# A graph network's edge loop: the second of two fetched tiles moves within the superblock

### What is the reference?

```python
# layer 0: h[src], h[dst] and an edge value go through W1, relu, W2
x = jnp.concatenate([h[src], h[dst], e], axis=1)
m = jax.nn.relu(x @ W1 + b1) @ W2 + b2
h_new = jax.ops.segment_sum(m, dst, num_segments=h.shape[0])
...
# layer 1: message of an edge, summed by destination
msg = jax.nn.relu(x[src] + edge_attr @ We + be)
aggr = jax.ops.segment_sum(msg, dst, num_segments=x.shape[0])
...
# layers 2 and 3 repeat a weighted segment sum 3 and 10 times
msgs = norm[:, None] * x[row]
x = jax.ops.segment_sum(msgs, col, num_segments=n)
```

### What does the change do?

`gather` and `select` each handle one tile of the two. On TensorE the second tile of superblock i+1 is fetched right behind the segment sums of superblock i, and the first tile of i+2 stays at the end of superblock i. On VectorE the first tile of i+1 is selected where both were; the second is selected behind the addition to `aggT`, and the source one-hot for i+2 follows it. Within a selection the reduction now follows its own multiplication at once.

```diff
@@ -810,15 +810,14 @@
                 d.tensor_tensor(SOH[:, 0:n], codes[:, b, GT - n:GT].unsqueeze(2).to_broadcast([P, n, SLICES, P]),
                                 qtab.unsqueeze(1).unsqueeze(3).to_broadcast([P, n, SLICES, P]), ALU.is_equal).then_inc(r.soh, 1)
 
-            def select(r, i, h, b):
-
-                for z, tile in enumerate(TILES[b]):
-                    v.wait_ge(r.y, fetched(h, b) + z + 1)
-                    d.scalar_tensor_tensor(psY[z], iota[:, 0:SLICES].unsqueeze(2).to_broadcast([P, SLICES, F]), hiS[:, tile - 8 + GT, ds(i, 1)], psY[z],
-                                           ALU.is_equal, ALU.mult).then_inc(r.sel, 1)
-                for z, tile in enumerate(TILES[b]):
-                    v.wait_ge(r.sel, 2 * fetched(h, b) + z + 1)
-                    d.tensor_reduce(G[:, b, tile, 0:F], psY[z].rearrange("p r f -> p f r"), AX, ALU.add).then_inc(r.sel, 1)
+            def select(r, i, h, b, z):
+
+                tile = TILES[b][z]
+                v.wait_ge(r.y, fetched(h, b) + z + 1)
+                d.scalar_tensor_tensor(psY[z], iota[:, 0:SLICES].unsqueeze(2).to_broadcast([P, SLICES, F]), hiS[:, tile - 8 + GT, ds(i, 1)], psY[z],
+                                       ALU.is_equal, ALU.mult).then_inc(r.sel, 1)
+                v.wait_ge(r.sel, 2 * fetched(h, b) + 2 * z + 1)
+                d.tensor_reduce(G[:, b, tile, 0:F], psY[z].rearrange("p r f -> p f r"), AX, ALU.add).then_inc(r.sel, 1)
 
             def pair_low(k, kh, b):
 
@@ -864,11 +863,13 @@
                 if k is not None:
                     pair_outer(k, kh, b)
                 if more:
-                    select(r, i + 1, hn, bn)
+                    select(r, i + 1, hn, bn, 0)
                 v.wait_ge(r.seg[b], h + 1 + 1)
                 v.wait_ge(r.agg[bn], hn + 1)
                 cols = aggT[0:F + 1, ds(base, SPAN)]
                 d.tensor_tensor(cols, psSeg[0:F + 1, 64 * b:64 * b + SPAN], cols, ALU.add).then_inc(r.agg[b], 1)
+                if more:
+                    select(r, i + 1, hn, bn, 1)
                 if exists(r, i + 2):
                     source_one_hot(r, h + 1, b)
 
@@ -881,7 +882,8 @@
                 v.wait_ge(s.hi_c, 1)
                 one_hots(R[0], 0, 0, 0)
                 source_one_hot(R[0], 0, 0)
-                select(R[0], 0, 0, 0)
+                for z in range(2):
+                    select(R[0], 0, 0, 0, z)
                 source_one_hot(R[0], 0, 1)
                 edge_loop(v, 0, superblock, None, after)
 
@@ -997,7 +999,8 @@
             def ordered1():
                 one_hots(R[1], 0, 0, 0)
                 source_one_hot(R[1], 0, 0)
-                select(R[1], 0, 0, 0)
+                for z in range(2):
+                    select(R[1], 0, 0, 0, z)
                 source_one_hot(R[1], 0, 1)
                 edge_loop(v, 1, superblock)
             by_order(v, lambda: general(R[1]), ordered1)
@@ -1463,14 +1466,13 @@
                         last = t.matmul(psPre[:, 2 * P * j:2 * P * j + 2 * P], EAT[:, b, P * j:P * j + P], WEBD, start=True, stop=True)
                 last.then_inc(r.pre[b], 1)
 
-            def gather(r, i, b):
+            def gather(r, i, g):
 
                 pe.wait_ge(r.soh, i + 1 + 1)
-                for g in range(len(TILES[b])):
-                    for a_ in range(SLICES):
-                        for z in range(PARTS):
-                            last = t.matmul(psY[g], SOH[:, g, a_, :], X[:, a_, z, :, :], start=a_ == z == 0, stop=a_ == SLICES - 1 and z == PARTS - 1)
-                    last.then_inc(r.y, 1)
+                for a_ in range(SLICES):
+                    for z in range(PARTS):
+                        last = t.matmul(psY[g], SOH[:, g, a_, :], X[:, a_, z, :, :], start=a_ == z == 0, stop=a_ == SLICES - 1 and z == PARTS - 1)
+                last.then_inc(r.y, 1)
 
             def superblock(r, i, h, b, k, kh, q, mb, qh, more):
                 hn, bn = following(h, b)
@@ -1484,6 +1486,8 @@
                     last = t.matmul(psSeg[0:F + 1, 64 * b:64 * b + SPAN], G[:, b, j, 0:F + 1], OH[:, b, j, 0:SPAN],
                                     start=j == 0, stop=j == 7)
                 last.then_inc(r.seg[b], 1)
+                if exists(r, i + 1):
+                    gather(r, i + 1, 1)
                 if more:
                     products(r, hn, bn)
                 if k is not None:
@@ -1496,7 +1500,7 @@
                                             outer[:, b, TPW * w + j, :].rearrange("p (c j) -> p c j", j=WIN), start=j == 0, stop=j == TPW - 1)
                     last.then_inc(s.pair_t[b], 1)
                 if exists(r, i + 2):
-                    gather(r, i + 2, b)
+                    gather(r, i + 2, 0)
 
             def after(i):
 
@@ -1524,7 +1528,8 @@
                 products(R[layer], 0, 0)
                 pe.wait_ge(s.tab, 5 * layer + 5)
                 gather(R[layer], 0, 0)
-                gather(R[layer], 1, 1)
+                gather(R[layer], 0, 1)
+                gather(R[layer], 1, 0)
                 edge_loop(pe, layer, superblock, None, None if layer else after)
                 pe.wait_ge(R[layer].agg[0], NSB // 2 + 1 + 1)
                 pe.wait_ge(R[layer].agg[1], NSB // 2 + 1)
```

### What does the profiler show before the change?

The page is one execution under the profiler, slowest core; times in us unless marked ns, Lnnn a source line. Parts: engine busy times, 40 slices in busy tenths (PEclk is TensorE's granted clock), DMA queues, the critical chain, the costliest instruction groups (busy, mean ns, idle before and its releaser), DMA issues.

```text
span 2739.5 us, 59857 instructions
## 1 busy us (share of the span) xinstructions
PE 2613.8 (95%) x18663; PEld 1740.3 (64%) x18663; DVE 1797.2 (66%) x3704; ACT 420.8 (15%) x1074; POOL 1158.5 (42%) x1229
## 2 busy tenths in 40 slices
PE   6899999999999599999999999499999999999998
PEld 5688888888888488888888887333333333333333
DVE  4688888888888599999999997486531111111114
ACT  2122222222222111111111111100110000000001
POOL 4466666666666277777777776000000000000000
PEclk9999999999999799999999999599999999999999
DMA  4222222222222333333333332099999999999997
GB/s 114 48 60 59 61 59 60 60 59 61 60 59 59 62 78 78 77 77 78 77 93 78 78 78 65 1 341 366 324 340 349 353 349 350 350 352 356 347 353 265
DMA packets 376594, 447.30 MB, mean 163 GB/s; under 512 B 154575, under 2 KB 193589, under 8 KB 373290
## 3 DMA queue, kind: packets, MB, share of 16 engines
q1 hardware_dynamic: 323834, 376.76, 42.3%
q0 software_dynamic: 38784, 39.79, 7.8%
q10 hardware_dynamic: 13920, 30.00, 3.0%
HBM read 416.03 MB, written 30.36 MB: 163 GB/s over the span
## 4 chain that ended last, share of the span: by engine, by line
PE 93%; DVE 3%; DMA 2%; ACT 1%; issue 1%; SPq 0%; POOL 0%; DVEq 0%; POOLq 0%; ACTq 0%
PE bank L1472 31%; PE bank L1652 30%; PE bank L1495 11%; PE bank L1484 7%; PE bank L1459 4%; PE bank L1463 3%; PE bank L1625 2%; PE bank L1448 2%; PE bank L1656 1%; DMA arena<-in_edge_weight 1%; DMA arena<-d_w 0%; PE bank L1606 0%; PE bank L1601 0%; ACT arena L1388 0%; PE bank L1588 0%
## 5 line engine op out<-in xcount | busy, mean ns | idle before, releaser
L1652 PE MATMUL bank<-arena 128*64 128x512 f32 (+1 forms) x4368 | 891.4, 543 | 36.0 <-DVE arena L1062 33.3
L1472 PE MATMUL bank<-arena 128*128 128x320 bf16 x6090 | 881.2, 301 | 7.4 <-DVE arena L810 7.4
L1472 PEld LDWEIGHTS bank<-arena 128*128 128x128 bf16 x6090 | 597.9, 98 | 249.4 <-DVE arena L810 8.9
L646 POOL DMA_INDIRECT arena<-d_p,arena x606 | 573.2, 946 | 301.2 <-issue 242.4
L646 POOL DMA_INDIRECT arena<-d_t,arena x606 | 571.8, 944 | 235.4 <-issue 194.3
L1652 PEld LDWEIGHTS bank<-arena 128*64 128x64 f32 x4368 | 316.3, 136 | 522.9 <-issue 465.0
L1107 DVE TENSOR_TENSOR arena<-bank,arena 128x256 f32<-128x256 f32 (+1 forms) x70 | 27.9, 398 | 572.5 <-PE bank L1625 572.4
L1495 PE MATMUL bank<-arena 128*128 128x150 f32 x2352 | 335.4, 290 | 0.0
L1495 PEld LDWEIGHTS bank<-arena 128*128 128x128 f32 x2352 | 319.7, 189 | 5.3
L817 DVE SCALAR_TENSOR_TENSOR bank<-arena,bank 128x320 f32<-128x320 f32 x404 | 222.8, 552 | 145.2 <-PE bank L1472 145.1
L810 DVE TENSOR_TENSOR arena<-arena,bank 128x1280 bf16<-128x1280 f32 x203 | 299.5, 1475 | 0.0
(11 more groups left out here) (200 smaller groups left out, 1594.9 us busy)
## 6 DMA issues: line engine op xcount, KB each, us to landing
arena<-d_w SPq DMA_DIRECT2D x312, 1024.0 KB, 8.7
arena<-d_code SPq DMA_DIRECT2D x203, 128.0 KB, 3.1
d_w<-arena ACTq DMA_DIRECT2D x24, 1024.0 KB
arena<-in_edge_attr SPq DMA_DIRECT2D x101, 128.0 KB
arena<-d_p,arena POOLq DMA_INDIRECT x606
arena<-d_t,arena POOLq DMA_INDIRECT x606
arena<-d_rec SPq DMA_DIRECT2D x588, 4.0 KB
arena<-d_q SPq DMA_DIRECT2D x202, 11.8 KB
```

The lines of the kernel that those rows point to most:

```text
L646: g.indirect_dma_start(G[:, b, j, 0:F], None, table, bass.IndirectOffsetOnAxis(ap=idx[:, b, j:j + 1], axis=0)).then_inc(r.g[b], 16)
L1472: last = t.matmul(psY[g], SOH[:, g, a_, :], X[:, a_, z, :, :], start=a_ == z == 0, stop=a_ == SLICES - 1 and z == PARTS - 1)
L1652: last = t.matmul(banks[t_ % 4][F * (n % 2):F * (n % 2) + F, 0:w_], old[:, n, :], right, start=n < 2, stop=False)
```

### What were the times without the change?

| what | value |
|---|---|
| time, median of three runs | 2739.72 us (2739.4 to 2741.28) |
| the profiled execution: time, span | 2741.31 us, 2739.5 us |
| busy in the span: TensorE, VectorE, ScalarE, GpSimd | 2613.8, 1797.2, 420.8, 1158.5 us |
| edge loop of layer 0, 100 to 900 us: TensorE busy, VectorE busy, granted clock | 795.21 us, 699.75 us, 1.00 |
| edge loop of layer 1, 1050 to 1700 us: TensorE busy, VectorE busy, granted clock | 650.00 us, 604.48 us, 1.00 |
| layer 0, TensorE starts in one superblock: segment sums, products, weight matrix, fetch, next transposes, next segment sums | 605.66, 606.77, 607.76, 609.31, 613.46, 613.89 us |
| layer 0, VectorE starts: source one-hot, addition of the message halves, end of the next one-hots' second instruction | 607.02, 609.58, 610.93 us |
| layer 1, TensorE starts: segment sums, products, weight matrix, fetch, next segment sums | 1404.44, 1405.36, 1406.30, 1407.85, 1411.99 us |

### What was predicted before the run?

TensorE's own work, 7.55 us per superblock in layer 1 and 8.23 in layer 0, was taken as the bound before. Rings 0.75 and 0.65 us longer, over 196 superblocks, add about 138 us: 2878 us, range 2845 to 2908.

### Faster or slower?

Run time went up by 4.9%.

The changed kernel takes 2874.1 us (median of 8 runs, 2871.39 to 2876.69), the kernel before on the same chip 2741.26 us (8 runs): a ratio of 1.0486, 95% interval 1.0475 to 1.0498, or 132.8 us more.

What follows compares the result with a forecast made beforehand.

Steps and rivals of the forecast that it cites:

- TensorE sets the pace before, and the change can only reorder: Both edge loops: TensorE hardly idles, 7.55 us per superblock in layer 1, 8.23 in layer 0; no matmul is taken away.
- The ring of layer 1: Layer 1, segment sums through second tile's fetch to next segment sums: 8.3 us against 7.55 of TensorE's work, 0.75 more.
- The ring of layer 0: Layer 0, the same path with transposes (0.43 us) before segment sums: about 8.9 us against 8.23, 0.65 more.
- 196 superblocks, 138 us: Both edge loops: the 196 superblocks that also build the weight matrix give about 138 us of loss.
- VectorE has idle time before the second selection: VectorE in the edge loops: it idles before the second selection, so its part was claimed to add nothing.
- On the other side: Ring closes within TensorE's work; layer 0 gains 0.19 us in each of 101 superblocks: 2720 us; chance of faster 0.03.
- The later layers stayed as they are: Layers after the two edge loops: claimed to stay as they are, with no change in time.
- the granted clock in the loops: Both edge loops: the granted clock was claimed to hold at 1.00.

### Why was the prediction right?

The prediction was 2878 us, between 2845 and 2908; measured were 2874.1 us against 2741.26 before. **The main cause is a ring of dependences that the change closes through the second tile's fetch.** Before, both tiles of the next superblock were fetched a superblock ahead, and TensorE's own work (7.555 us per superblock in layer 1, 8.198 in layer 0) set the pace. After, the segment sums of one superblock must run before the fetch, then fetch, selection, source one-hot, message addition and relu follow one another, and only then can the next segment sums run: 8.31 us in layer 1's trace. With that fetch moved one TensorE stage later (0.95 us in layer 1) the kernel took 3076.8 us; with half of the source one-hot taken out of the ring it took 2789.2 us. In the loops the instructions, their durations and the granted clock (1.00) were the same.

- *TensorE sets the pace before, and the change can only reorder.* Right. Before, TensorE shows no idle time in 650 us of layer 1; after, 43.8 us of idle time in a stretch as long. The Trainium skill, Perfetto Trace Analysis, section Identifying the Most-Contended Engine, holds matmul busy time to be a poor measure of nearness to TensorE's peak and advises the share of peak arithmetic and the share of time in weight loads. This trace agrees as to busy time and weight loads: in layer 1 the pace falls by 10.3% (7.555 to 8.424 us a step), the busy share only from 100% to 93.3%, the weight loads' share from 82.7% to 72.6% (537.26 of 650 us, then 471.92 of 650).
- *The ring of layer 1 is 8.3 us.* Right for one step of two: 8.31. The terms: 0.94, 2.40, 1.00, 2.56, 1.36 and 0.05 us measured, against 0.92, 2.39, 1.04, 2.56, 1.36 and 0.05. The other step is 8.52: the segment sums then start 0.24 us behind the relu's end (1504.15 to 1504.39) and not 0.05. This was not in the sum; it makes the mean loss 0.87 per step where 0.75 was said.
- *The ring of layer 0 is 8.9 us.* Too long: the mean step is 8.640. Its own terms gave less than was written: 0.92, 2.24, 0.15, 1.04 and 2.56, then 1.35 to the end of the one-hots, 0.05 and 0.43 make 8.74. The rest is mostly the one-hots, which end 1.21 to 1.23 us after the start of the message addition, where 1.35 was read in one superblock; before, the closing copy took 0.29 us in about half of the superblocks, after always 0.16 to 0.17. It is this branch that binds: in all 95 steps the transposes start 0.04 to 0.06 us behind that copy. The loss is 0.44 per step where 0.65 was said.
- *196 superblocks, 138 us.* That the total came so close (133.7 us between the spans) is in part luck, for the misses cancel: layer 0 lost 42.0 us in 95 steps, about 20 less than forecast, and layer 1 83.4 in 96, about 11 more. The first four steps, which were not counted, cost 11.4 us, as VectorE waited 14.1 us for fetches there and 2.6 before; about 3 of the 11.4 are an estimate of what a lower granted clock (0.55 to 0.61 in three fetches) adds. All else gave back 3.1.
- *VectorE has idle time before the second selection, so its part of the change adds nothing.* Only half right. VectorE's order alone, with TensorE's fetch left as it was, took 2842.3 us: it closes a ring of its own, from the segment sums over the addition, the selection and the one-hot to the next fetch (8.15 us in layer 1). Inside the full change it helps, for with TensorE's order alone, where the longer selection stands in the ring, the kernel took 2948.6 us. The two losses, 101.8 and 208.2 us, do not add to the 132.8 of both.
- *On the other side: the ring closes within TensorE's own work, layer 0 gains 0.19 us per superblock, and 2720 us come out.* It did not. How near that lies was seen where the one-hot was built in two halves: in layer 1's superblocks that stand outside a loop, the step was 7.56 us again, and the gain in layer 0 was there too, 7.96 us in every second step against a mean of 8.198 before.

The later layers stayed as they are (1034.5 us before and 1034.1 after, from layer 1's last segment sums to the end), and so did the granted clock in the loops, as was forecast. What stays open is the 0.24 us that every second step of layer 1 waits behind the relu: it goes with the loop's body of two superblocks, but what the engine does in it is not shown.

### What carries over to other kernels?

When a stage is moved to where its result is used, write down the path from that point back to itself in the next iteration, over all engines, and compare its length with the busiest engine's work per iteration; the longer of the two is the new pace, although each engine alone has time to spare. Work that was fetched an iteration ahead is slack, and giving it up puts its latency into the ring. If a ring is too long, fill the wait in it with independent work that stands behind it: here half a one-hot of 0.81 us, moved into a wait of 1.0 to 1.3 us, gave back 84.9 of 132.8 us. Look also for links that only an engine's program order puts into the path: here the source one-hot and the weight matrix's instructions, 2.48 us in layer 1, stand ahead of a message addition that does not need them. Moving all of them was not tried.

### What did the runs show of the hardware?

The turn of the hardware loop cost nothing here while an engine still had a long instruction running, and showed on VectorE once that instruction was short. After the change VectorE starts the first instruction of the loop's body 0.08 us ahead of the end of the 1.48 us one-hot before it. With the one-hot in two halves only 0.81 us run at that point, and VectorE idled there for nothing that the profile shows (0.48 us in one superblock of layer 0, 0.3 to 0.9 in most others); the alternation of the steps then cost 0.4 to 0.8 us in every second superblock, and more once in sixteen, where the outer loop turns too.

On TensorE it is less clear. After the change the step of layer 1 alternates between 8.31 and 8.52 us, the loop's body being two superblocks, and in the last superblocks, written out without a loop, it is 8.23 three times in a row. But in layer 0, where TensorE also waits at the head of the body (weight loads 0.40 us), both steps are 8.62 to 8.63 us, and only one in sixteen is 8.88 to 8.90. The split into loop turn, register loads and waits that the sequencer handles was not measured.

The Trainium skill, Runtime: NRT & Kernel Launch, section Instruction fetch mechanics, says that a taken branch to a target outside the fetched window stalls until the page has come. That is not what these 0.2 and 0.5 us are, as far as the profile records the fetches: it lists 35 and 21 packets on the two instruction queues of the kernel after, and in its trace none of them starts between 214 and 994 us or between 1090 and 1814 us, where both loops turned dozens of times. In the kernel with the one-hot in two halves none starts between 200 and 924 us or between 1038 and 1729 us.
